# Gather indices of a graph network brought to a fixed tile by SyncE's DMA queue, four groups at a time, in place of POOL copies

## The chip, the cores and the metric

The kernel runs on one core of a Trainium2 chip. The metric is the device time of one execution in microseconds. Five engines work side by side, each through its own list of instructions, and meet at semaphores: PE (matrix products), ACT and DVE (element-wise work), POOL (element-wise work and here the issuing of gathers), and SP (SyncE, which here only waits and issues DMAs).

## The reference

50,000 nodes with 128 features each and 50,000 edges (`src`, `dst`, sorted by `dst`) go through four graph layers. Each layer's output is added to its input and normalised:

```python
x = _layernorm(x + gnn0(x, edges))   # relu(LN(mlp((1+eps)*x + sum of x[src] per dst) + x))
x = _layernorm(x + gnn1(x, edges))   # two graph convolutions, 128 -> 256 -> 128, degree-normalised
x = _layernorm(x + gnn2(x, edges))   # relu(0.9 * propagated x + 0.1 * x)
x = _layernorm(x + gnn3(x, edges))   # per edge: alpha * x[src] @ weight of its relation, summed per dst
```

Every layer needs `x[src]`: for each edge, the row of its source node. These rows are fetched by an indirect DMA (a gather), 128 rows at a time, with one index per partition.

## The kernel before, in words

**Tiling.** Edges and nodes are both cut into 98 groups (`NG`) of 4 tiles (`G`) of 128 rows. The index list lies in SBUF as `src_idx`, 128 partitions by 392 columns: column 4q+t holds the 128 indices of tile t of group q. The kernel gives every gather its index column at a fixed address: inside a loop that is a column of a small tile, described below.

**Stages.** Five stages gather, one after another, with a barrier and the clearing of the stage's semaphores between them (`phase`, line 93 in the profile): `gin_layer`, `gcn_hidden`, `propagate` with the prefix `gcn2_`, `propagate` with the prefix `appnp_`, and `messages`. A sixth, `collect`, gathers nothing. The profile prints the tiles of the third stage as `gcn_` too; its gathers read `yz_t`, its POOL work lies from 1422 to 1938 us. Between the stages stand blocks for unsorted graphs (`general_sums`), which are passed over on this input.

**Loops.** `sweep` runs a stage on one engine: steps 0 to 9 (`HEAD`) are written out, then a hardware loop of 11 rounds with 8 steps each (`UNROLL`), then the tail. In step s an engine works on group s minus a lag, which makes a software pipeline. The step's place in the ring (m, or u) is known when the code is written; s itself is a register inside the loop.

**POOL's list, per step.** `fill_ring` first waits for a free ring slot (`sums_ready` of group s-6; the ring has 8 slots of 4 tiles, in `messages` 4 slots and a wait for `turned` of group s-4), then calls `idx_gather` (line 405 in the profile), which issues four gathers for group s. In steps 0 to 9 these take their index column from `src_idx`; in the loop they take it from the small tile `idx` (`sidx` in `messages`), 128 by 32, which has one fixed place for each of the 8 groups of a round. Every second step POOL copies the next two groups' indices, 8 columns, from `src_idx` to `idx` (line 399) and waits for its own copy before the next gather. In `messages` POOL also adds two 128x1024 halves per step (line 1350).

**PE, ACT, DVE.** PE sums the gathered rows of group s-2 in step s by products with selection matrices (`window_sums`, lines 435 and 439), once group s has landed. In `propagate` ACT scales the residual rows of group s-2 (`xr`, line 1166), then the sums of s-3 (`v`, line 1175), and normalises; DVE mixes and takes statistics.

**SyncE.** Its queue loads the rows of each group in order: `xin` in `gin_layer`, `yin` in `gcn_hidden`, `yin` (line 1111) and, in `gcn2_`, also `rin` (line 1113) in `propagate`. Eight groups are held, and a load waits until the group eight back has been used (line 1110: `sums_ready`). In `messages` SyncE stores the result of group s-7 (`mo`, line 1324).

Of the kernel before, what the change touches and what calls it, by code (L numbers as in the profile page):

```python
# [6 lines left out]
I32 = mybir.dt.int32  # L7
# [5 lines left out]
P = 128  # L13
G = 4
WIN = 3
RING = 8
UNROLL = 8
HEAD = 10
# [5 lines left out]
def build(nc, x, src, dst, ea1, ea2, etype, eps, W1, b1, W2, b2, gamma, beta,  # L24
# [42 lines left out]
    with ExitStack() as whole:  # L67
# [36 lines left out]
        src_idx = hold("src_idx", [P, NT + G * 2], I32)  # L104
# [303 lines left out]

# [219 lines left out]
        def gin_layer():  # L628
          W = D + 1
          with ExitStack() as ctx:  # L630
# [5 lines left out]
            def ps(name, shape):  # L636
# [19 lines left out]
            (ring_ones, idx_in, turn, weight_set, sel_ready, sums_ready, agg_ready, deg_ready, degs, zT_turned, zT_ready,  # L656
             h_done, hT_ready, r_done, stat, rs_ready, nm_ready, xn_ready, mix, y_ready, x_tail, sdeg_ready,
             dinv_ready) = (sem("gin_" + n) for n in (
                "ring_ones", "idx_in", "turn", "weight_set", "sel_ready", "sums_ready", "agg_ready", "deg_ready", "degs",
                "zT_turned", "zT_ready", "h_done", "hT_ready", "r_done", "stat", "rs_ready", "nm_ready", "xn_ready",  # L660
                "mix", "y_ready", "x_tail", "sdeg_ready", "dinv_ready"))
            gathered = landed
            x_in = [sem(f"gin_x_in{i}") for i in range(RING)]
# [12 lines left out]
            @block.sync  # L676
            def _(sp):
                def step(s, m, on):
                    if on(LOAD):
                        q, slot = s - LOAD, (m - LOAD) % RING  # L680
                        if on(LOAD + RING):
                            sp.wait_ge(mix, 3 * (q - RING) + 3)
                        if isinstance(q, int) and q == NG - 1:
                            sp.dma_start(xin[:, slot, 0:FULL, :], grouped(x, q, FULL * P)).then_inc(x_in[slot], 16)
                            sp.dma_start(xin[0:REST, slot, FULL, :], x[(q * G + FULL) * P:N, :]).then_inc(x_tail, 16)
                        else:
                            sp.dma_start(xin[:, slot, :, :], grouped(x, q)).then_inc(x_in[slot], 16)
                sweep(step, LOAD)(sp)

# [206 lines left out]
        def gcn_hidden():  # L896
          with ExitStack() as ctx:
# [5 lines left out]
            def ps(name, shape):  # L903
# [14 lines left out]
            (idx_in, turn, sel_ready, sums_ready, own_ready, a_ready, aT_turned, aT_ready, h_done, hT_ready, z_done,  # L918
             y_ready) = (sem("gcn_" + n) for n in (
                "idx_in", "turn", "sel_ready", "sums_ready", "own_ready", "a_ready", "aT_turned", "aT_ready",  # L920
                "h_done", "hT_ready", "z_done", "y_ready"))
            gathered = landed
            y_in = [sem(f"gcn_y_in{i}") for i in range(RING)]
# [5 lines left out]
            @block.sync  # L929
            def _(sp):  # L930
                def step(s, m, on):
                    if on(LOAD):
# [4 lines left out]
                sweep(step, LOAD)(sp)  # L937

# [123 lines left out]
        def propagate(pre, from_t, res_t, to_t, keep):  # L1062
          bias_form = keep is None
          with ExitStack() as ctx:
# [5 lines left out]
            def ps(name, shape):  # L1070
# [20 lines left out]
            (idx_in, turn, sel_ready, sums_ready, xr_ready, v_ready, mix, stat, rs_ready, nm_ready, y_ready,  # L1091
             scale_ready) = (sem(pre + n) for n in (
                "idx_in", "turn", "sel_ready", "sums_ready", "xr_ready", "v_ready", "mix", "stat",
                "rs_ready", "nm_ready", "y_ready", "scale_ready"))
            gathered = landed
            y_in = [sem(f"{pre}y_in{i}") for i in range(RING)]
# [7 lines left out]
            def _(sp):  # L1104
                def step(s, m, on):
                    if on(LOAD):
# [7 lines left out]
                sweep(step, LOAD)(sp)  # L1114

# [140 lines left out]
        def messages():  # L1256
          SLOTS = 4
          with ExitStack() as ctx:
# [5 lines left out]
            def ps(name, shape):  # L1264
# [31 lines left out]
            (w_in, consts, dve_step, r_turned, r_copied, r_hid, r_alpha, folded, idx_in, turn, passed, hot_ready,  # L1296
             turned, xT_ready, hotT_ready, coef_done, coef_ready, rel_done, acc) = (sem("msg_" + n) for n in (
                "w_in", "consts", "dve_step", "r_turned", "r_copied", "r_hid", "r_alpha", "folded", "idx_in",
                "turn", "passed", "hot_ready", "turned", "xT_ready", "hotT_ready", "coef_done", "coef_ready",
                "rel_done", "acc"))  # L1300
            turned_hot, scaled, rested, final = (sem("msg_" + n) for n in ("turned_hot", "scaled", "rested", "final"))
            m_out = [sem(f"msg_out{i}") for i in range(2)]
            src_in, r_in = landed[:SLOTS], landed[SLOTS]
# [5 lines left out]
            def _(sp):  # L1309
# [10 lines left out]
                def step(s, m, on):  # L1320
                    if on(STORE):
# [3 lines left out]
                sweep(step, STORE)(sp)  # L1325
                for b in range(2):
# [394 lines left out]
```

## Time and profile before

| | before |
|---|---|
| runs | 3763.75, 3758.79, 3762.98 us; median 3762.98 |
| profiled execution | 3756.05 us, of which 3754.3 us span |
| busy: PE, DVE, ACT, POOL | 3102.9, 2600.6, 2446.0, 2579.9 us |
| gathers on POOL | 5 stages x 392 |
| index copies on POOL | 5 stages x 45 |
| TensorE clock granted, mean | 0.936 of full speed |

The profile is one execution, taken by the hardware. Busy time is summed per engine; an idle stretch carries the name of what ended it, and "issue" means that nothing the profile shows was waited for. In the rows on stages, each engine's busy us is followed by its number of instructions; after the five engines stand the granted clock, the mean busy share of the 16 DMA engines and GB/s. All times in the rows below are microseconds from the start of the span unless marked ns.

### The profile page before, as it was taken

How to read it: one execution, taken by the hardware profiler on the slowest of the kernel's cores; microseconds unless marked ns; L12 is line 12 of the kernel's file. 1: busy time of each engine (PE TensorE's matmuls, PEld its weight loads, DVE VectorE, ACT ScalarE, POOL GpSimd, SP SyncE). 2: the span in 40 equal slices, each digit the busy share in tenths (PEclk: the TensorE clock that was granted, in tenths of full speed). 3: DMA queues.
4: the chain of work that ended last, by engine and by line, in shares of the span. 5: the costliest groups of instructions: out<-in, count | busy, mean ns of one | idle time of the engine just before them, and what ended most of it. 6: DMA issues, size and time to landing. Idle time of an engine off the chain costs nothing. (4 is left out here: it accounts for less than half of the span.)

```text
span 3754.3 us, 93543 instructions
## 1 busy us (share of the span) xinstructions
PE 3102.9 (83%) x18787; PEld 2429.1 (65%) x18788; DVE 2600.6 (69%) x9547; ACT 2446.0 (65%) x7362; POOL 2579.9 (69%) x2512
## 2 busy tenths in 40 slices
PE   0999999949999994776655776749999999979997
PEld 0788888838888884666655666644444444439897
DVE  3588888843344334777765777756888888877888
ACT  0477777746666664777765777765666666645777
POOL 3766676437666636777757777758888888845665
PEclk9999999979999997888978888879999999989999
DMA  2344444334444436666644555532222222226775
GB/s 54 82 118 119 118 118 118 101 95 133 133 133 131 130 90 173 201 202 192 202 134 132 153 148 151 149 103 57 66 62 62 66 62 62 66 68 184 222 222 170
DMA packets 741313, 467.83 MB, mean 125 GB/s; under 512 B 53347, under 2 KB 709518, under 8 KB 741102
## 3 DMA queue, kind: packets, MB, share of 16 engines
q1 hardware_dynamic: 419246, 207.71, 19.5%
q0 software_dynamic: 63296, 129.40, 13.2%
q10 hardware_dynamic: 258560, 128.39, 11.7%
q8 instruction: 73, 1.20, 0.1%
q14 instruction: 138, 1.13, 0.1%
HBM read 311.03 MB, written 154.25 MB: 124 GB/s over the span
## 5 line engine op out<-in xcount | busy, mean ns | idle before, releaser
L1402 PE MATMUL msg_rel<-msg_relw,msg_xsT 128*128 128x512 f32 x1568 | 724.9, 606 | 7.4 <-DVE msg_odd L1502 1.8
L435 PE MATMUL gcn_sums<-gcn_ring,gcn_sel 128*128 x3344 | 520.1, 298 | 241.3 <-ACT gcn_v L1175 74.8
L1447 ACT ACTIVATE msg_parts<-msg_rel,msg_coef 128x128 f32<-128x128 f32 x1568 | 446.9, 368 | 298.1 <-PE msg_rel L1402 298.1
L435 PEld LDWEIGHTS gcn_sums<-gcn_ring,gcn_sel 128*128 128x128 f32 x3344 | 465.4, 208 | 262.8 <-issue 259.2
L1402 PEld LDWEIGHTS msg_rel<-msg_relw,msg_xsT 128*128 128x128 f32 x1568 | 282.4, 190 | 373.6 <-issue 235.6
L405 POOL DMA_INDIRECT gin_ring<-in_x,gin_idx x352 | 392.0, 1114 | 150.4 <-issue 113.3
L473 DVE TENSOR_TENSOR gcn_sel<-dst_win,gcn_line 128x1024 f32<-128x1024 f32 (+1 forms) x222 | 254.0, 1155 | 330.3 <-PE gcn_sums L435 330.3
L435 PE MATMUL appnp_sums<-appnp_ring,appnp_sel 128*128 x1672 | 314.8, 321 | 186.1 <-ACT appnp_v L1175 82.7
L405 POOL DMA_INDIRECT msg_xs<-x_t,msg_sidx x352 | 397.7, 1130 | 94.6 <-issue 94.5
L405 POOL DMA_INDIRECT gcn_ring<-y_t,gcn_idx x352 | 335.8, 954 | 142.5 <-issue 106.1
L405 POOL DMA_INDIRECT gcn_ring<-yz_t,gcn_idx x352 | 350.9, 997 | 101.3 <-issue 92.6
L405 POOL DMA_INDIRECT appnp_ring<-y_t,appnp_idx x352 | 350.9, 997 | 101.3 <-issue 92.6
L435 PEld LDWEIGHTS appnp_sums<-appnp_ring,appnp_sel 128*128 128x128 f32 x1672 | 269.9, 226 | 203.9 <-issue 201.7
L435 PE MATMUL gin_sums<-gin_ring,gin_sel 128*128 x1672 | 260.0, 281 | 52.5 <-DMA gin_ring<-in_x,src_idx 33.5
L435 PE MATMUL col_sums<-col_ring,col_sel 128*128 x1672 | 260.8, 282 | 26.5 <-DVE col_sel L482 12.7
L435 PEld LDWEIGHTS gin_sums<-gin_ring,gin_sel 128*128 128x128 f32 x1672 | 223.6, 194 | 58.7 <-issue 57.7
L1350 POOL TENSOR_TENSOR msg_parts<-msg_parts 128x1024 f32<-128x1024 f32 x98 | 231.7, 2365 | 29.8 <-ACT msg_parts L1447 28.3
L435 PEld LDWEIGHTS col_sums<-col_ring,col_sel 128*128 128x128 f32 x1672 | 226.0, 197 | 30.8 <-issue 30.4
L1498 DVE TENSOR_SCALAR msg_even<-msg_rel,msg_coef 128x128 f32<-128x128 f32 x392 | 134.1, 342 | 151.6 <-PE msg_rel L1402 151.6
L984 PEld LDWEIGHTS gcn_zp<-cw,gcn_hT 128*128 128x128 f32 x1568 | 190.4, 192 | 48.1 <-issue 48.1
L1175 ACT ACTIVATE appnp_v<-appnp_sums,appnp_dscale 128x128 f32<-128x128 f32 x392 | 110.8, 364 | 148.8 <-PE appnp_sums L439 140.3
L1175 ACT ACTIVATE gcn_v<-gcn_sums,gcn_dscale 128x128 f32<-128x128 f32 x392 | 111.0, 365 | 144.2 <-PE gcn_sums L439 128.6
(236 smaller groups left out, 7819.7 us busy)
## 6 DMA issues: line engine op xcount, KB each, us to landing
y_t<-gin_yo ACTq DMA_DIRECT2D x98, 256.0 KB, 2.6
gcn_yin<-y_t SPq DMA_DIRECT2D x98, 256.0 KB, 2.9
yz_t<-gcn_yo ACTq DMA_DIRECT2D x98, 256.0 KB
gcn_yin<-yz_t SPq DMA_DIRECT2D x98, 256.0 KB, 3.1
gcn_rin<-y_t SPq DMA_DIRECT2D x98, 256.0 KB, 3.9
y_t<-gcn_yo ACTq DMA_DIRECT2D x98, 256.0 KB
appnp_yin<-y_t SPq DMA_DIRECT2D x98, 256.0 KB
x_t<-appnp_yo ACTq DMA_DIRECT2D x98, 256.0 KB
```

The source lines that it names most:

```text
L405: nc.gpsimd.indirect_dma_start(out=tabs[0][:, m * G + t, 0:D], out_offset=None, in_=tabs[1][:, :], in_offset=bass.IndirectOffsetOnAxis(ap= ...
L435: ins = nc.tensor.matmul(sums[t], sel[:, i * G + t, :], rows[:, bass.ds(((where[t] + i) & last) * (D + 1), sums[t].shape[-1])], start=(i = ...
L473: return nc.vector.tensor_tensor(sel[:, first:first + n, :], dst_win[:, bass.ds(q * (G * WIN) + first, n)].unsqueeze(2).to_broadcast([P, n ...
L984: ins = nc.tensor.matmul(zp[:, t, :], hT[b][:, h, t * P:(t + 1) * P], cw2[:, h, :], start=(h == 0), stop=(h == H2 - 1))
L1175: nc.scalar.activation(v[b][:, t, :], sums[b][:, t, :], ACT.Copy, scale=dscale[:, bass.ds(q * G + t, 1)]).then_inc(v_ready, 1)
L1350: nc.gpsimd.tensor_tensor(half, half, parts[w][:, 2:4, :, :], ALU.add).then_inc(rested, 1)
L1402: ins = nc.tensor.matmul(rel[t % 2][:, h * B // 2:(h + 1) * B // 2, :].rearrange("p b d -> p (b d)"), xsT[:, c, t * P:(t + 1) * P], relw[: ...
L1447: nc.scalar.activation(parts[c][:, i - DV, t, :], rel[t % 2][:, i, :], ACT.Copy, scale=coef[:, c, t, i:i + 1]).then_inc(scaled, 1)
L1498: ins = nc.vector.tensor_scalar(to, rel[t % 2][:, i, :], coef[:, c, t, i:i + 1], None, ALU.mult)
```

## The change

The copy on POOL is taken out. The index tile `idx` is treated as two halves of four groups each. SyncE's queue fills one half at a time by a DMA from `src_idx` (128 rows of 16 indices), with one semaphore per half. In each round of 8 steps, SyncE waits at place 1 until the four groups that used the second half last have landed (`gathered_up_to`), and fills it for groups s+3 to s+6; at place 5 it does the same for the first half. This stands ahead of the load (in `messages`, the store) of the same step. The first half is filled at step 0. POOL waits for a half's semaphore at places 0 and 4, ahead of its gathers. `src_idx` becomes 8 columns longer, since the last round's DMA reads past the list. At the end SyncE waits for all these DMAs. Each stage has one semaphore more.

```diff
@@ idx_gather
-            if u % 2 == 1 and (not isinstance(q, int) or q == HEAD - 1):
-                to = (u + 1) % UNROLL * G
-                nc.gpsimd.tensor_copy(idx[:, to:to + 2 * G], src_idx[:, bass.ds((q + 1) * G, 2 * G)]).then_inc(idx_in, 2)
-            if not isinstance(q, int) and u % 2 == 0:
-                pool.wait_ge(idx_in, q - (HEAD - 2))
+            place = (u - HEAD) % UNROLL
+            if not isinstance(q, int) and place % HALF == 0:
+                pool.wait_ge(idx_in[place // HALF], (q - place - HEAD) * (16 // UNROLL) + 16)
                 pool.sem_inc(turn, 1)
             for t in range(G):
-                column = src_idx[:, q * G + t:q * G + t + 1] if isinstance(q, int) else idx[:, u * G + t:u * G + t + 1]
+                column = src_idx[:, q * G + t:q * G + t + 1] if isinstance(q, int) else idx[:, place * G + t:place * G + t + 1]
...
+        def bring_idx(sp, s, m, idx, idx_in, slots, ring, turn):
+
+            def half(h, first):
+                sp.dma_start(idx[:, h * HALF * G:(h + 1) * HALF * G],
+                             src_idx[:, bass.ds(first * G, HALF * G)]).then_inc(idx_in[h], 16)
+
+            def gathered_up_to(q, u):
+                for back in range(HALF):
+                    slot = (u - back) % ring
+                    sp.wait_ge(slots[slot], base[slot] + nth(q - back, slot, ring, 16 * G))
+                    sp.sem_inc(turn, 1)
+
+            place = (m - HEAD) % UNROLL
+            if isinstance(s, int):
+                if s == 0:
+                    half(0, HEAD)
+                return
+            if place == 1:
+                gathered_up_to(s - 2, m - 2)
+                half(1, s - 1 + HALF)
+            if place == HALF + 1:
+                gathered_up_to(s - 2, m - 2)
+                half(0, s - 1 + HALF)
+
+        def all_idx(sp, idx_in):
+            loops = (NG - HEAD) // UNROLL
+            sp.wait_ge(idx_in[0], 16 * (loops + 1))
+            sp.wait_ge(idx_in[1], 16 * loops)
...
@@ SyncE's block of each of the five stages
                 def step(s, m, on):
+                    bring_idx(sp, s, m, idx, idx_in, gathered, RING, turn)
                     if on(LOAD):
...
                 sweep(step, LOAD)(sp)
+                all_idx(sp, idx_in)
```

## Rows read from the trace of the kernel before

**Rows 1.** Busy time by stage: stretch, length, PE, PEld, DVE, ACT, POOL, clock, DMA.
```profile
90.00:780.00 690.00, 643.32 (x4710) 548.18 (x4710) 559.19 (x2442) 477.91 (x1170) 445.17 (x431) 0.98 0.39 108
810.00:1412.00 602.00, 585.38 (x4024) 487.20 (x4024) 234.28 (x584) 401.00 (x1069) 371.94 (x426) 0.99 0.44 123
1450.00:1962.00 512.00, 349.33 (x2408) 332.66 (x2408) 386.06 (x1558) 377.05 (x1247) 380.76 (x415) 0.87 0.66 188
2000.00:2517.00 517.00, 359.00 (x2408) 341.64 (x2408) 386.10 (x1558) 379.00 (x1255) 382.93 (x417) 0.86 0.50 142
2565.00:3360.00 795.00, 781.74 (x2183) 355.97 (x2181) 653.96 (x1918) 501.08 (x1814) 665.59 (x506) 1.00 0.23 62
```

**Rows 2.** POOL's waits, whole span: waiting line, releaser: total us, times, longest.
```profile
POOL gin_ring L405 <- PE gin_sums L439: 36.8, 21, 4.2
POOL gcn_ring L405 <- PE gcn_sums L435: 35.7, 38, 1.8
...
POOL appnp_ring L405 <- PE appnp_sums L439: 1.5, 5, 0.3
POOL gcn_ring L405 <- PE gcn_sums L439: 1.5, 5, 0.3
```

**Rows 3.** POOL's groups in gcn2 and appnp: busy us, mean ns | idle before, releasers.
```profile
L405 POOL DMA_INDIRECT gcn_ring<-yz_t,gcn_idx x352 | 350.9, 997 | 101.3 <-issue 92.6 <-POOL gcn_idx L399 7.2 <-PE gcn_sums L439 1.5
L399 POOL COPY gcn_idx<-src_idx 128x8 int32 (+1 forms) x45 | 11.7, 261 | 0.2
...
L405 POOL DMA_INDIRECT appnp_ring<-y_t,appnp_idx x352 | 350.9, 997 | 101.3 <-issue 92.6 <-POOL appnp_idx L399 7.2 <-PE appnp_sums L439 1.5
L399 POOL COPY appnp_idx<-src_idx 128x8 int32 (+1 forms) x45 | 12.5, 277 | 0.2
```

**Rows 4.** POOL's timeline in appnp: start, duration, instruction, [idle before it].
```profile
2204.59 0.95 POOL L405 DMA_INDIRECT appnp_ring<-y_t,appnp_idx  x1 [0.30 <-PE appnp_sums L439]
...
2208.77 0.97 POOL L405 DMA_INDIRECT appnp_ring<-y_t,appnp_idx  x1 [0.30 <-issue]
2209.75 0.19 POOL L399 COPY appnp_idx<-src_idx 128x8 int32 x1
2210.11 0.97 POOL L405 DMA_INDIRECT appnp_ring<-y_t,appnp_idx  x1 [0.17 <-POOL appnp_idx L399]
...
2388.36 1.31 POOL L405 DMA_INDIRECT appnp_ring<-y_t,appnp_idx  x1 [0.17 <-POOL appnp_idx L399]
```

**Rows 5.** POOL's timeline in msg, the additions of three steps and the copy.
```profile
2903.70 2.36 POOL L1350 TENSOR_TENSOR msg_parts<-msg_parts 128x1024 f32<-128x1024 f32 x1
...
2911.97 2.36 POOL L1350 TENSOR_TENSOR msg_parts<-msg_parts 128x1024 f32<-128x1024 f32 x1
2914.26 0.67 POOL L399 COPY msg_sidx<-src_idx 128x8 int32 x1
...
2920.23 2.37 POOL L1350 TENSOR_TENSOR msg_parts<-msg_parts 128x1024 f32<-128x1024 f32 x1
```

**Rows 6.** appnp: PE's waits for gathered rows, then the timeline of ACT and PE.
```profile
PE appnp_sums L435 <- DMA appnp_ring<-y_t,appnp_idx: 22.1, 9, 3.3
...
2203.67 1.26 ACT L1166 ACTIVATE appnp_xr<-appnp_yin,appnp_rscale 128x128 f32<-128x128 f32 x4
...
2206.31 0.80 PE L435 MATMUL appnp_sums<-appnp_ring,appnp_sel 128*128 x4 [1.76 <-DMA appnp_ring<-y_t,appnp_idx]
```

**Rows 7.** SyncE's wait in gcn2; DMA issues with KB each and us to landing.
```profile
SPq L1110 <- PE gcn_sums L439: 342.9, 84, 12.2
...
gcn_rin<-y_t SPq DMA_DIRECT2D x98, 256.0 KB, 3.9
...
cb1c<-in_L_gnn_b SPq DMA_DIRECT2D x2, 0.5 KB, 3.9
```

**Rows 8.** Timeline at the boundary between gcn2 and appnp.
```profile
1965.14 0.38 ACTq L1150 DMA_DIRECT2D y_t<-gcn_yo  x1
1972.67 3.58 SPq L1111 DMA_DIRECT2D appnp_yin<-y_t  x6
```

More of the change, by code:

```diff
@@ L17 @@
 UNROLL = 8
+HALF = UNROLL // 2
 HEAD = 10
@@ L103, in build @@
         dst_win = hold("dst_win", [P, NT * WIN])
-        src_idx = hold("src_idx", [P, NT + G * 2], I32)
+        src_idx = hold("src_idx", [P, NT + G * UNROLL // 2], I32)
         dst_idx = hold("dst_idx", [P, NT], I32)
@@ L655, in gin_layer @@
             rp = [ps(f"rp{i}", [P, G, D]) for i in range(4)]
-            (ring_ones, idx_in, turn, weight_set, sel_ready, sums_ready, agg_ready, deg_ready, degs, zT_turned, zT_ready,
+            (ring_ones, turn, weight_set, sel_ready, sums_ready, agg_ready, deg_ready, degs, zT_turned, zT_ready,
              h_done, hT_ready, r_done, stat, rs_ready, nm_ready, xn_ready, mix, y_ready, x_tail, sdeg_ready,
              dinv_ready) = (sem("gin_" + n) for n in (
-                "ring_ones", "idx_in", "turn", "weight_set", "sel_ready", "sums_ready", "agg_ready", "deg_ready", "degs",
+                "ring_ones", "turn", "weight_set", "sel_ready", "sums_ready", "agg_ready", "deg_ready", "degs",
                 "zT_turned", "zT_ready", "h_done", "hT_ready", "r_done", "stat", "rs_ready", "nm_ready", "xn_ready",
@@ L662, in gin_layer @@
             gathered = landed
+            idx_in = [sem(f"gin_idx_in{i}") for i in range(2)]
             x_in = [sem(f"gin_x_in{i}") for i in range(RING)]
@@ L917, in gcn_hidden @@
             line, line_ready = ps("line", [P, P]), sem("gcn_line_ready")
-            (idx_in, turn, sel_ready, sums_ready, own_ready, a_ready, aT_turned, aT_ready, h_done, hT_ready, z_done,
+            (turn, sel_ready, sums_ready, own_ready, a_ready, aT_turned, aT_ready, h_done, hT_ready, z_done,
              y_ready) = (sem("gcn_" + n) for n in (
-                "idx_in", "turn", "sel_ready", "sums_ready", "own_ready", "a_ready", "aT_turned", "aT_ready",
+                "turn", "sel_ready", "sums_ready", "own_ready", "a_ready", "aT_turned", "aT_ready",
                 "h_done", "hT_ready", "z_done", "y_ready"))
             gathered = landed
+            idx_in = [sem(f"gcn_idx_in{i}") for i in range(2)]
             y_in = [sem(f"gcn_y_in{i}") for i in range(RING)]
@@ L931, in step @@
                 def step(s, m, on):
+                    bring_idx(sp, s, m, idx, idx_in, gathered, RING, turn)
                     if on(LOAD):
@@ L937, in _ @@
                 sweep(step, LOAD)(sp)
+                all_idx(sp, idx_in)
             @block.gpsimd
@@ L1090, in propagate @@
             line, line_ready = ps("line", [P, P]), sem(pre + "line_ready")
-            (idx_in, turn, sel_ready, sums_ready, xr_ready, v_ready, mix, stat, rs_ready, nm_ready, y_ready,
+            (turn, sel_ready, sums_ready, xr_ready, v_ready, mix, stat, rs_ready, nm_ready, y_ready,
              scale_ready) = (sem(pre + n) for n in (
-                "idx_in", "turn", "sel_ready", "sums_ready", "xr_ready", "v_ready", "mix", "stat",
+                "turn", "sel_ready", "sums_ready", "xr_ready", "v_ready", "mix", "stat",
                 "rs_ready", "nm_ready", "y_ready", "scale_ready"))
             gathered = landed
+            idx_in = [sem(f"{pre}idx_in{i}") for i in range(2)]
             y_in = [sem(f"{pre}y_in{i}") for i in range(RING)]
@@ L1105, in step @@
                 def step(s, m, on):
+                    bring_idx(sp, s, m, idx, idx_in, gathered, RING, turn)
                     if on(LOAD):
@@ L1114, in _ @@
                 sweep(step, LOAD)(sp)
+                all_idx(sp, idx_in)
             @block.gpsimd
@@ L1302, in messages @@
             m_out = [sem(f"msg_out{i}") for i in range(2)]
+            idx_in = [sem(f"msg_idx_in{i}") for i in range(2)]
             src_in, r_in = landed[:SLOTS], landed[SLOTS]
@@ L1320, in step @@
                 def step(s, m, on):
+                    bring_idx(sp, s, m, sidx, idx_in, src_in, SLOTS, turn)
                     if on(STORE):
@@ L1325, in _ @@
                 sweep(step, STORE)(sp)
+                all_idx(sp, idx_in)
                 for b in range(2):
```

5 lines of the change are left out of this document (2 added, 3 removed).

## The prediction, made before the changed kernel was run

> **What bounds the kernel now.** I read the profile in this order: the busy table by stage, what POOL waited for, POOL's groups by line, a few microseconds of POOL's own sequence in three stages, and last what PE and SyncE waited for.
>
> The busy table [rows 1] gives the five stages that gather. (The sixth, after 3390 us, gathers nothing and is not touched.) PE is busy 643 of 690 us in the first stage ("gin"), 585 of 602 in the second ("gcn"), and 782 of 795 in the message stage ("msg"). In the third and fourth stage ("gcn2", which the profile also prints as gcn, from about 1422 us, and "appnp") PE is busy only 349 of 512 and 359 of 517 us, ACT and DVE 377 to 386. A busy sum cannot say who leads there, for POOL shows only 381 and 383.
>
> What POOL waited for [rows 2] decides it. In gin and gcn POOL stood waiting for PE's sums, 36.8 and 35.7 us ahead of gathers alone: POOL has time to spare there. In gcn2 and appnp the same wait is 1.5 us in all, 5 times each. So POOL never ran out of free ring slots there: it ran through its own list from first to last, and a stage lasts as long as that list. The idle time in it, 92.6 us of "issue" in each [rows 3], is the fixed 0.30 us that stands between any two gathers [rows 4]. PE's waits in appnp agree: it waited for gathered rows 22.1 us in 9 pieces [rows 6], which a PE with a backlog would not do.
>
> **Part 1: the copy goes from POOL.** There are 45 copies per stage, one in the head and one for each two groups of the loop: (98 - 10) / 2 = 44. What one takes out of POOL's list is read off [rows 4]. The gather at 2208.77 ends at 2209.74, the copy runs from 2209.75 for 0.19, then 0.17 us pass until the gather at 2210.11. Without a copy, gather follows gather after 0.30. The gather behind a copy also takes 0.97 where 0.95 is usual. So a copy costs its own duration + 0.17 + 0.02 - 0.30.
> appnp [rows 3]: 12.5 + 45 x 0.17 + 45 x 0.02 - 45 x 0.30 = 12.5 + 7.6 + 0.9 - 13.5 = 7.5 us. gcn2: 11.7 in place of 12.5, so 6.7 us. Together 14.2: the upper bound.
> The mean copy takes 277 and 261 ns [rows 3], the undisturbed one 190 [rows 4]. The excess is time in which something held the copy up. If whatever holds it up holds up the next gather instead, that part is not saved: 45 x 0.19 + 7.6 + 0.9 - 13.5 = 3.5 us a stage, 7.1 together, the lower bound. The other gathers average 997 ns over an undisturbed 950, so a gather that takes the copy's place would be held up by 45 ns on average: 45 x 0.045 = 2.0 us a stage. That is the nearest row to the question, and I take 14.2 - 4.0 = 10.2, rounded up to 11, because some gathers behind a copy are held up today as well (the one at 2388.36 took 1.31).
> The Trainium skill (GPSIMD Engine Reference, section 1, Specifications) says POOL shares its SBUF interfaces with VectorE, with contention from DVE instructions that have two SBUF inputs; appnp has such DVE instructions in every group. The spread between 190 and 277 ns fits that. By that rule alone the disturbance would pass to the gather and the saving would be the lower bound.
>
> **Where the copy goes and nothing comes back.** In gin and gcn POOL waits for PE, so a shorter list makes a longer wait: 0 us. In msg POOL shows no wait, yet I take 0 as well, from [rows 5]: the 128x1024 additions start at 2903.70, 2911.97 and 2920.23. The first interval holds no copy and is 8.27 us; the second holds one of 0.67 us and is 8.26. A loop whose period doesn't see the copy isn't set by it; PE is busy 782 of 795 us there. The gathers in the copy's interval are merely shorter.
>
> **Part 2: the waits on POOL.** Before, one wait for the copy every two groups; after, one wait for a DMA every four. A wait already satisfied costs nothing that shows: the gather at 2204.59 comes behind the wait for a free slot, and its gap is 0.30 like any other [rows 4].
>
> **Part 3: the index DMA on SyncE's queue.** 1 + 22 per stage, 128 rows of 64 bytes each. No transfer of this form is in the trace. The smallest that is, 0.5 KB, landed in 3.9 us; I bound this one between the 2.0 us that a gather takes to land (ends 2204.29, PE starts at 2206.31 [rows 4, 6]) and 3.9 [rows 7]. What matters is when it is issued. At place 1 and 5 of the loop, in step s, SyncE waits until group s-2 has landed, at a time I call L, and then issues the indices of groups s+3 to s+6. A group takes POOL (350.9 + 101.3 + 12.5) / 88 = 5.28 us [rows 3]. Group s-1 began at L - 2.0; s+3 begins four groups later, at L + 19.1. Landed by L + 4 or 5, the indices are 14 us early. POOL waits for nothing: 0 us.
> In gin SyncE first has to pass the wait for `mix` of group s-11, which DVE gives in its step s-4, when PE has summed about group s-6. POOL may start s+3 only after the sum of s-3: three groups of about 690 / 98 = 7 us early. In msg SyncE first passes the store of group s-8, which leaves three groups of 8.27 us. In gcn SyncE's own waits for ACT lie eight groups back: no loss.
>
> **Part 4: what is queued behind SyncE's new wait.** The loads of `yin` and, in gcn2, `rin` stand behind it. Today SyncE waits 342.9 us in gcn2 for a freed slot [rows 7], so loads run up to seven groups ahead. After the change the load of group s-1 leaves only after L, and those of s, s+1 and s+2 leave right behind it. Who waits: ACT's `xr` of s-1, some 2.6 us before PE's sum of the same group (2203.67 against 2206.31 [rows 6]). PE sums s-1 when s+1 has landed, at L + 15.8; ACT wants `rin` at L + 13.2. It lands 3.9 us after issue [rows 7], with 1 us of issue about L + 5: 8 us of cover, 0 us lost. PE needs `yin` later still. In the other stages this load is smaller or the cover larger.
>
> **Part 5: the edges.** The first half is issued ahead of the stage's loads, about 0.4 us, while PE has to wait for three groups of gathers (15 us) anyway: 0. Each of five stages clears one semaphore more on POOL. From the last store's issue at 1965.14 to the next stage's first load at 1972.67 are 7.5 us for 33 clears, the store's landing and a barrier [rows 8]: between 0 and 7.5 / 33 = 0.23 us a clear. I take 0.1, five times: +0.5 us.
>
> **Sum.** -11 + 0.5 = -10.5 us. The profiled run took 3756.05 us (span 3754.3), so 3745.5 by its own clock; it stood 6.9 us below the median of the runs shown, 3762.98, and the same saving off the median gives 3752.5.
>
> **The rivals.**
> *Part of the cover is false, or another engine leads next* (time within 0.2%, about 3759). PE in appnp waited 22.1 us for rows [rows 6], not in every group, so the loop of PE, ACT and DVE isn't far behind POOL. If it sets the pace at once, or if the saving is the lower bound (7.1 - 0.5 = 6.6 us, 3756.4), less than 7.5 us is gained. Against a loss of all of it: POOL waited only 1.5 us for PE in a whole stage.
> *Slower: the loads of gcn2 come too late.* SyncE now lets four groups' `yin` and `rin` go at once, 8 x 256 KB = 2 MB. The stage moves 188 GB/s at a DMA share of 0.66 [rows 1], so the engines full would move about 285. With about 94 GB/s of that taken by gathers and stores, 2 MB need 11 us. If the engines serve the burst mixed instead of in order, the first load lands with the last, at L + 1 + 11 + its latency, past L + 13.2. From there each microsecond late costs 22 in the stage (twice in each of 11 loops). At 1 us late: 22 - 10.5 = +11.5, 3774.5. For it: today these loads go out one group at a time. Against it: PE and POOL have their own slack of up to three groups, and the first load is first in its queue.
> *The index DMA itself is late.* Here I put only 3 in 100, within the slower case: it needs SyncE 14 us behind. The Trainium skill (DMA: Bandwidth & Descriptors, section on the anatomy of one DMA) gives about 2.0 us fixed for any DMA, ten times the copy; if every one of 110 were exposed, an estimate by that page would be +220 us. The rows leave no place for it.
> *Faster still: msg too.* If POOL's unbroken list sets msg's period after all, each of its copies gives 0.67 + 0.16 + 0.02 - 0.30 = 0.55 us, 45 x 0.55 = 25 us more: 3728. Against it stand the equal intervals of [rows 5].
>
> **How the numbers follow.** Forecast 3752.5 (gain of 7.5 to 15 us): 0.58. Within 0.2%, which is about what a measurement of this kernel can tell from no change (7.5 us): 0.26. Slower: 0.10. Msg too: 0.06. Faster is 0.58 + 0.06 = 0.64. The range leaves out msg's case and most of the slow one: 3744 (the upper bound of the saving and 4 us for the scatter of runs) to 3767.
>
> **What would show it.** Right: no copies on POOL, and in gcn2 and appnp POOL's idle before gathers is 0.30 throughout; gcn2 and appnp each 4 to 7 us shorter from first gather to last; gin, gcn and msg as long as before (msg's interval still 8.27), with POOL's wait for PE longer in gin and gcn. Mean gather near 997 ns: at 1 us and above, the lower bound holds. Wrong: a POOL wait for an index DMA; ACT waiting for `rin` inside gcn2 other than at its start, or POOL's wait for PE's sums well over 1.5 us there; msg shorter.

## The result, and the profile after

The changed kernel took 3720.08 us in the median of 4 runs (3718.38 to 3721.51), the kernel before 3761.92 (4 runs). The ratio is 0.989, 95% interval 0.9878 to 0.9902: 41.8 us faster. The forecast was 3752.5 with a range down to 3744, so the time lies outside the range. The profiled execution took 3718.38 us, 37.7 less than that of before.

Where the time went is read from the last store of each stage. The view is that of a tile's instructions; the two numbers ahead of the last semicolon are the start of the first and of the last one. First the changed kernel:

```profile
L787 ACTq DMA_DIRECT2D y_t<-gin_yo x98: 378/383/461, 147.1 to 782.4; - x98
...
L1029 ACTq DMA_DIRECT2D yz_t<-gcn_yo x98: 378/383/444, 834.3 to 1412.9; - x98
L1187 ACTq DMA_DIRECT2D y_t<-gcn_yo x98: 378/383/451, 1469.9 to 1956.6; - x98
...
L1187 ACTq DMA_DIRECT2D x_t<-appnp_yo x98: 378/383/479, 2012.9 to 2502.8; - x98
...
L1362 SPq DMA_DIRECT2D msg_t<-msg_mo x98: 372/376/401, 2554.1 to 3323.2; - x98
```

and the kernel before:

```profile
L756 ACTq DMA_DIRECT2D y_t<-gin_yo x98: 378/383/453, 148.4 to 785.0; - x98
...
L995 ACTq DMA_DIRECT2D yz_t<-gcn_yo x98: 378/383/401, 836.2 to 1412.5; - x98
L1150 ACTq DMA_DIRECT2D y_t<-gcn_yo x98: 378/384/431, 1468.6 to 1965.1; - x98
...
L1150 ACTq DMA_DIRECT2D x_t<-appnp_yo x98: 378/383/426, 2020.9 to 2518.2; - x98
...
L1324 SPq DMA_DIRECT2D msg_t<-msg_mo x98: 372/372/400, 2569.7 to 3361.6; - x98
```

The differences of these ends give each stage's length:

| stage | before | after | change |
|---|---|---|---|
| gin (to its last store) | 785.0 | 782.4 | -2.6 |
| gcn | 627.5 | 630.5 | +3.0 |
| gcn2 | 552.6 | 543.7 | -8.9 |
| appnp | 553.1 | 546.2 | -6.9 |
| msg | 843.4 | 820.4 | **-23.0** |
| the rest of the span | 392.7 | 393.5 | +0.8 |

gcn2 and appnp became shorter as forecast, by 15.8 us together where 11 was forecast. The message stage, for which I forecast 0, gave 23 us. Its busy times, and POOL's groups, are these (busy table by stage as [rows 1], then groups by line as [rows 3]):

```profile
2550.00:3320.00 770.00, 761.34 (x2182) 362.25 (x2181) 636.82 (x1914) 500.82 (x1812) 612.30 (x461) 1.00 0.24 64
```
```profile
L404 POOL DMA_INDIRECT gin_ring<-in_x,gin_idx x352 | 388.6, 1104 | 193.8 <-PE gin_sums L467 107.2 <-issue 86.6
L404 POOL DMA_INDIRECT msg_xs<-x_t,msg_sidx x352 | 371.7, 1056 | 93.8 <-issue 85.3
L404 POOL DMA_INDIRECT gcn_ring<-yz_t,gcn_idx x352 | 347.9, 988 | 107.3 <-issue 100.9 <-PE gcn_sums L467 6.4
L404 POOL DMA_INDIRECT appnp_ring<-y_t,appnp_idx x352 | 347.7, 988 | 107.3 <-issue 100.6 <-PE appnp_sums L467 6.7
L404 POOL DMA_INDIRECT gcn_ring<-y_t,gcn_idx x352 | 332.0, 943 | 186.2 <-PE gcn_sums L463 95.8 <-issue 90.4
L1389 POOL TENSOR_TENSOR msg_parts<-msg_parts 128x1024 f32<-128x1024 f32 x98 | 230.6, 2353 | 60.6 <-ACT msg_parts L1486 60.5
```

In gin and gcn POOL now waits 107.2 and 95.8 us for PE ahead of gathers, where it waited 36.8 and 35.7 [rows 2]. Most of that growth is a change of name only, for POOL also waited ahead of its copies, and part of what was "issue" is now laid to PE. The idle time as a whole tells what the copies were worth. Before, in gin:

```profile
L405 POOL DMA_INDIRECT gin_ring<-in_x,gin_idx x352 | 392.0, 1114 | 150.4 <-issue 113.3 <-PE gin_sums L439 36.8 <-POOL gin_idx L399 0.3
L399 POOL COPY gin_idx<-src_idx 128x8 int32 (+1 forms) x45 | 19.1, 424 | 22.3 <-PE gin_sums L439 20.9 <-issue 1.2
```

Idle time was 150.4 + 22.3 us and is 193.8, so 21.1 more; the work that fell away is 19.1 us of copies and 3.4 of gathers (392.0 to 388.6). The copies' time went into the wait. In gcn2 and appnp POOL still runs without a pause: the 6.4 and 6.7 us laid to PE are the usual gaps of 0.30 that a semaphore of PE's happened to end in. In msg POOL now waits for ACT ahead of nearly every addition, 60.5 us in all, where it waited hardly at all once the loop was running.

### The profile page after: what moved, and what is told of

It is laid out like the page before. It is cut to its first block and busy times, and to the rows that moved or that the text cites. A ratio compares the mean times of both kernels' runs of the same rounds, so it can differ in the third digit from the quotient of the medians.

```text
span 3716.7 us, 93920 instructions
## 1 busy us (share of the span) xinstructions
PE 3077.5 (83%) x18787; PEld 2436.1 (66%) x18788; DVE 2570.1 (69%) x9547; ACT 2437.6 (66%) x7362; POOL 2459.9 (66%) x2287
## 3 DMA queue, kind: packets, MB, share of 16 engines
q0 software_dynamic: 63296, 129.40, 13.5%
## 5 line engine op out<-in xcount | busy, mean ns | idle before, releaser
L1441 PE MATMUL msg_rel<-msg_relw,msg_xsT 128*128 128x512 f32 x1568 | 704.9, 601 | 4.5 <-DVE msg_odd L1541 4.2
L404 POOL DMA_INDIRECT gin_ring<-in_x,gin_idx x352 | 388.6, 1104 | 193.8 <-PE gin_sums L467 107.2
L404 POOL DMA_INDIRECT gcn_ring<-y_t,gcn_idx x352 | 332.0, 943 | 186.2 <-PE gcn_sums L463 95.8
L404 POOL DMA_INDIRECT msg_xs<-x_t,msg_sidx x352 | 371.7, 1056 | 93.8 <-issue 85.3
L463 PE MATMUL col_sums<-col_ring,col_sel 128*128 x1672 | 262.1, 283 | 25.3 <-DVE col_sel L510 16.8
L1389 POOL TENSOR_TENSOR msg_parts<-msg_parts 128x1024 f32<-128x1024 f32 x98 | 230.6, 2353 | 60.6 <-ACT msg_parts L1486 60.5
```

The lines of the kernel that those rows point to most:

```text
L404: nc.gpsimd.indirect_dma_start(out=tabs[0][:, m * G + t, 0:D], out_offset=None, in_=tabs[1][:, :], in_offset=bass.IndirectOffsetOnAxis(ap= ...
L463: ins = nc.tensor.matmul(sums[t], sel[:, i * G + t, :], rows[:, bass.ds(((where[t] + i) & last) * (D + 1), sums[t].shape[-1])], start=(i = ...
L1389: nc.gpsimd.tensor_tensor(half, half, parts[w][:, 2:4, :, :], ALU.add).then_inc(rested, 1)
L1441: ins = nc.tensor.matmul(rel[t % 2][:, h * B // 2:(h + 1) * B // 2, :].rearrange("p b d -> p (b d)"), xsT[:, c, t * P:(t + 1) * P], relw[: ...
```

## What the message stage does: two positions

Here is one interval of the kernel before in the message stage, where POOL's addition ran from 2903.70 to 2906.06 [rows 5]. DVE's timeline:

```profile
2904.26 0.35 DVE L1498 TENSOR_SCALAR msg_even<-msg_rel,msg_coef 128x128 f32<-128x128 f32 x1 [1.47 <-PE msg_rel L1402]
2904.52 0.34 DVE L1498 TENSOR_SCALAR msg_odd<-msg_rel,msg_coef 128x128 f32<-128x128 f32 x1
2904.78 0.34 DVE L1502 SCALAR_TENSOR_TENSOR msg_even<-msg_rel,msg_coef,msg_even 128x128 f32<-128x128 f32 x1
2905.04 0.34 DVE L1502 SCALAR_TENSOR_TENSOR msg_odd<-msg_rel,msg_coef,msg_odd 128x128 f32<-128x128 f32 x1
2905.30 1.32 DVE L1518 TENSOR_TENSOR msg_mo<-msg_even,msg_odd 128x512 f32<-128x512 f32 x1
```

The four instructions whose first input comes from PSUM ran at their usual 0.34 beside POOL's addition. The fifth reads two tiles in SBUF; it took 1.32, and ends 0.68 (its usual time) behind about 2905.94, just when POOL's addition is done. In the changed kernel (POOL, then DVE):

```profile
2854.13 2.34 POOL L1389 TENSOR_TENSOR msg_parts<-msg_parts 128x1024 f32<-128x1024 f32 x1 [0.39 <-ACT msg_parts L1486]
```
```profile
2856.75 0.69 DVE L1557 TENSOR_TENSOR msg_mo<-msg_even,msg_odd 128x512 f32<-128x512 f32 x1
```

POOL's addition starts as soon as ACT lets it and is over by 2856.47; DVE's addition comes 0.28 later and takes 0.69. I call this the **fast position**, with an interval of 7.95 us, and the other the **slow position**, with 8.27. In the slow one each engine holds the other: POOL's addition makes DVE's late, and DVE's additions stretch POOL's gathers (1.23, 1.32 and 1.33 us where 0.95 is usual), so that POOL's next addition is about a microsecond late again. A gather is stretched when it begins inside one of DVE's additions (2907.75, for one, inside the addition from 2907.58 to 2908.25). One that has begun when an addition starts is not: the gather at 2856.62 of the changed kernel took 0.95, with the addition of 2856.75 inside it.

That DVE is late would not matter if nobody waited for DVE. PE does: it may overwrite a PSUM tile only when DVE has read it (`acc`), and ACT waits for PE in turn. Behind DVE's held addition, PE's weight load and then ACT's last products of the group (kernel before):

```profile
2907.71 0.30 PEld L1402 LDWEIGHTS msg_rel<-msg_relw,msg_xsT 128*128 128x128 f32 x2 [0.89 <-DVE msg_odd L1502]
2909.73 1.14 ACT L1447 ACTIVATE msg_parts<-msg_rel,msg_coef 128x128 f32<-128x128 f32 x4 [0.90 <-PE msg_rel L1402]
```

and the same two places in the changed kernel:

```profile
2858.68 0.45 PEld L1441 LDWEIGHTS msg_rel<-msg_relw,msg_xsT 128*128 128x128 f32 x2 [0.41 <-DVE msg_odd L1541]
2860.86 1.14 ACT L1486 ACTIVATE msg_parts<-msg_rel,msg_coef 128x128 f32<-128x128 f32 x4 [0.58 <-PE msg_rel L1441]
```

ACT's wait is 0.32 us longer, which is the difference of the two intervals (8.27 - 7.95). So that is where the held addition lengthens the group.

The Trainium skill (GPSIMD Engine Reference, section 1, Specifications) says that POOL shares its SBUF interfaces with VectorE and contends with DVE instructions that have two SBUF inputs. The trace agrees: 1.32 us in place of 0.68 for the instruction with two, an unchanged 0.34 for the ones with one operand from PSUM. Its page SBUF — State Buffer (Terms, shared port pair) says how: the ports are locked, exclusively and for the whole instruction, and "the loser fully blocks". The trace agrees within 0.12 us: the addition's usual 0.68, counted from POOL's end at 2906.06, gives 2906.74, and it ended at 2906.62.

**Theory A (interlock):** the copies matter because they throw the loop into the slow position, which then holds itself. **Theory B (list):** POOL's unbroken list sets the interval, and each copy costs its own length. Both give about 23 us: A by some 86 intervals at 0.32 less ten lapses of 0.53 that the changed kernel has at its loop jumps, B as priced in the prediction (25). They part on what few copies do, on where a copy stands, and on moves that leave POOL's list alone.

## The experiments

### msg_only and not_msg: which stages

msg_only keeps the old copies in gin, gcn, gcn2 and appnp; not_msg keeps them in the message stage. A stage that is given one semaphore in place of two takes the old copy and wait on POOL, and SyncE brings it no indices. The diff is against the changed kernel, for one stage:

```diff
-            idx_in = [sem(f"msg_idx_in{i}") for i in range(2)]
+            idx_in = sem("msg_idx_in")
...
+            if not isinstance(idx_in, list):
+                if u % 2 == 1 and (not isinstance(q, int) or q == HEAD - 1):
+                    to = (u + 1) % UNROLL * G
+                    nc.gpsimd.tensor_copy(idx[:, to:to + 2 * G], src_idx[:, bass.ds((q + 1) * G, 2 * G)]).then_inc(idx_in, 2)
...
+                place = u
```

> The DMA scheme in the message stage alone; the other four stages keep POOL's copies. Theory A (interlock): in the kernel before, POOL's 128x1024 addition and DVE's first two-input addition of a group stand in each other's way (that DVE addition takes 1.3 us instead of 0.68), and the copy on POOL brings the two back into that position; without it the interval of a group is 7.95 us instead of 8.27. Theory B (list): POOL's unbroken list sets the interval, and each copy costs its own time. Both expect about 23 us off the kernel before: 3739 us. A expects DVE's addition msg_mo<-msg_even,msg_odd at 0.68 us. If the 23 us came from elsewhere, nothing changes: 3762.

> The DMA scheme in gin, gcn, gcn2 and appnp; the message stage keeps its copies. If the stages add up, 41.8 - 23 = 19 us off the kernel before: 3743 us, with gcn2 and appnp each 9 us shorter from first to last gather and 1 us given back at each stage boundary. The message stage keeps intervals of 8.27 us. If the message stage only gained because its start was moved by what comes ahead of it, it gains here too: 3720.

Measured: msg_only 3730.51 us, ratio 0.9929 (0.9912 to 0.9945), -30 us off the 3760.47 of before beside it. not_msg 3746.92 us, ratio 0.997 (0.9958 to 0.9981), -13.5. Together -43.5 against -41.8 for both. msg_only's message stage is 820.7 us long, not_msg's 843.4, as in the kernels after and before. So the message stage gains by its own copies, not by what comes ahead of it, and it is more than half of the gain. Both totals missed what was expected, msg_only by 7 us more than 23, not_msg by 5 less than 19. The shorter gathers, which came with msg_only and not with not_msg, are worth 6 to 7 us in these profiles (see gcn2 and appnp below). In not_msg gcn2 and appnp are 549.7 and 547.1 us long (-2.9 and -6.0).

### dummy8, dummy2_early, dummy2_late: how many copies, and where

All three are the changed kernel with a copy of 128x8 put back on POOL in the message stage.

```diff
+                        if not isinstance(s, int) and m == 5:
+                            nc.gpsimd.tensor_copy(spare[:], src_idx[:, bass.ds((s + 1) * G, 2 * G)]).then_inc(copied, 8)
+                            pool.wait_ge(copied, s - 5)
+                            pool.sem_inc(turn, 1)
                         idx_gather(pool, s, m, slot, sidx, (xs, x3_t), idx_in, src_in[slot], turn)
```

dummy2_early has `m % 2 == 1` in place of `m == 5` (and the counts that go with it); dummy2_late has the same copies behind `idx_gather`. In one thing these copies are not like the old ones: POOL waits for them at once, whereas it waited for an old copy only ahead of the next step's gathers (the wait stands under `u % 2 == 0`, the copy under `u % 2 == 1`).

> The changed kernel, with one copy of 128x8 on POOL put back into the message stage in every eighth step (11 in all, into a spare tile, waited for like the old one), ahead of the gathers. Theory A (interlock): each copy throws the loop into the slow position, and it stays there until something lets it out, so far more is lost than 11 copies: 10 to 23 us, 3730 to 3743, with the intervals between copies at 8.27. Theory B (list): 11 x 0.55 = 6 us at most, less the 0.4 us that POOL now waits for ACT in each group: 3720 to 3726, with only the intervals that hold a copy longer.

> The changed kernel, with the copy of 128x8 put back into the message stage in every second step (44 in all), ahead of the gathers, where the old one stood. Theory A (interlock): the slow position is taken from the first copy on and held; four times the copies of dummy8 cost no more than dummy8: 3745 to 3752, intervals 8.27 with and without a copy. Theory B (list): four times what 11 copies cost.

> The same 44 copies and waits as dummy2_early, but behind the four gathers and ahead of the 128x1024 addition, where POOL waits for ACT 0.4 us in the changed kernel. Theory A: the copy no longer pushes the gathers into DVE's additions and fits into that wait but for some 0.1 us: the loop stays in the fast position, near 7.95 us an interval, 3720 to 3728. Theory B: POOL's list is as long as in dummy2_early, so the time is that of dummy2_early, 3745 to 3752. Gathers take 952 ns if the presence of a copy in the message stage decides that (6 us more), 944 if not.

| | copies, place | us, median | ratio to before (95%) |
|---|---|---|---|
| changed kernel | none | 3720.08 | 0.989 (0.9878 to 0.9902) |
| dummy8 | 11, ahead of the gathers | 3750.0 | 0.9972 (0.9962 to 0.9982) |
| dummy2_early | 44, ahead of the gathers | 3756.01 | 0.9999 (0.9983 to 1.0016) |
| dummy2_late | 44, behind the gathers | 3725.56 | 0.9928 (0.99 to 0.9956) |

The message stage alone shows it best: 845.7 us with eleven copies, 25.3 more than in the changed kernel; 853.7 with four times as many, only 8.0 more again; and 820.7 with the same 44 behind the gathers, 0.3 more than with none. Theory B can't give either the 25.3 or the 0.3. (Nine of dummy2_late's ten runs took 3722 to 3732 us, one 3767.0; there is no profile of that one.) The first copy of dummy8 at work, DVE's first addition and POOL:

```profile
2607.23 2.35 POOL L1394 TENSOR_TENSOR msg_parts<-msg_parts 128x1024 f32<-128x1024 f32 x1 [0.40 <-ACT msg_parts L1491]
2609.52 0.19 POOL L1386 COPY msg_spare<-src_idx 128x8 int32 x1
...
2610.52 0.98 POOL L404 DMA_INDIRECT msg_xs<-x_t,msg_sidx  x1 [0.81 <-POOL msg_spare L1386]
...
2616.05 2.36 POOL L1394 TENSOR_TENSOR msg_parts<-msg_parts 128x1024 f32<-128x1024 f32 x1
```
```profile
2609.85 0.68 DVE L1562 TENSOR_TENSOR msg_mo<-msg_even,msg_odd 128x512 f32<-128x512 f32 x1
...
2617.86 1.11 DVE L1562 TENSOR_TENSOR msg_mo<-msg_even,msg_odd 128x512 f32<-128x512 f32 x1
```

Ahead of the copy POOL has 0.40 us in hand (its wait for ACT). The copy falls ahead of DVE's addition (2609.85 to 2610.53), the next gather starts at that addition's end, 2610.52, where it would have been about 2609.7, the 0.40 is used up, and POOL's next addition comes 8.82 us behind the last. It meets DVE's first addition, which takes 1.11. From there on every interval without a copy is 8.26 to 8.29. Over the loop, DVE's groups (2600 to 3250) of dummy8 and of dummy2_late:

```profile
L1562 DVE TENSOR_TENSOR msg_mo<-msg_even,msg_odd 128x512 f32<-128x512 f32 x79 | 105.2, 1331 | 0.0
```
```profile
L1562 DVE TENSOR_TENSOR msg_mo<-msg_even,msg_odd 128x512 f32<-128x512 f32 x81 | 55.5, 685 | 0.0
```

Outside the message stage the time of dummy8 rose in gcn2 and appnp (550.2 and 550.5 us), where gathers take 952 ns again; see below. The 5.5 us of dummy2_late are of that kind as well: its gcn2 takes 550.0 us.

Theory A missed in two figures. dummy8 and dummy2_early lie above its ranges (3743 and 3752), and the intervals with a copy are not 8.27 but 8.51 to 8.54, ten of them in dummy8 and 42 in dummy2_early. One of dummy2_early:

```profile
2904.28 2.37 POOL L1394 TENSOR_TENSOR msg_parts<-msg_parts 128x1024 f32<-128x1024 f32 x1
...
2908.06 0.98 POOL L404 DMA_INDIRECT msg_xs<-x_t,msg_sidx  x1 [0.81 <-POOL msg_spare L1386]
...
2912.81 2.36 POOL L1394 TENSOR_TENSOR msg_parts<-msg_parts 128x1024 f32<-128x1024 f32 x1
```

POOL runs without a pause in the slow position, and there each of these copies costs 0.25 us of its own: 2.5 us in dummy8 and 10.5 in dummy2_early, which is the 8.0 between them. To that extent theory B is right. The old copies cost nothing there (8.27 with and without), and the likely reason, not tried by itself, is that wait: 0.81 us lie between this copy and the next gather, 0.16 to 0.17 behind an old one.

### before_shift and after_shift: a move on DVE, and a miss

DVE's three additions come one tile later.

```diff
-                        if on(FINAL) and t < 3:
+                        if on(FINAL) and t > 0:
```

> The kernel before with all its copies; only DVE's three additions of the message stage each come one tile later (after tiles 1, 2, 3 instead of 0, 1, 2). Theory A: DVE's first addition then starts some 1.3 us later, when POOL's addition has ended; it takes 0.68 us in place of 1.3, the interval falls to 7.95 and the time by 20 to 26 us, to 3737, with every copy still there. Theory B: POOL's list is unchanged, and so is the time: 3761.

> The changed kernel with the same shift of DVE's additions. Theory A: the loop is in the fast position already except in its first five steps (8.28 us) and at each of the 10 loop jumps (8.48): at most 5 x 0.33 + 10 x 0.5 = 7 us can be won, 3713 to 3720. Later additions could also delay the store by a tile (about 1 us at the end). Theory B has nothing to say beyond 3720.

Both went the wrong way. before_shift took 3810.64 us, ratio 1.0138 (1.0109 to 1.0167); after_shift 3791.73, ratio 1.0091 (1.0062 to 1.0119). The interval is 8.84 in every step, with copies and without. before_shift, POOL and DVE:

```profile
2908.21 2.71 POOL L1350 TENSOR_TENSOR msg_parts<-msg_parts 128x1024 f32<-128x1024 f32 x1 [1.27 <-ACT msg_parts L1447]
```
```profile
2908.03 0.68 DVE L1518 TENSOR_TENSOR msg_mo<-msg_mo,msg_parts 128x512 f32<-128x512 f32 x1
...
2908.63 2.37 DVE L1486 TENSOR_TENSOR msg_hot<-typ,iota_row 128x64 f32<-128x64 f32 x1
```

I had counted three instructions of DVE with two SBUF inputs, and there is a fourth: the one-hot comparison `msg_hot`, 0.21 us long when nobody is in its way. Behind the moved additions it began 0.42 us into POOL's addition and was held for its whole length: 2.37 us, until 2911.00, while POOL's addition ended at 2910.92. The first addition itself was freed, as theory A had it (0.68 at 2904.15 in that timeline). The mechanism stands; the instruction that it strikes was another. The copies make no difference here (8.84 either way), but POOL waits 1.1 to 1.3 us per interval for ACT, so this pair doesn't part the theories.

### before_shift_hot and after_shift_hot: the move mended

`msg_hot` goes behind tile 1's products as well, for the group one further on than in its old place, so it is no later for its reader than before.

```diff
-                    if on(HOT):
-                        q, b = s - HOT, (m - HOT) % 2
-                        if on(HOT + 2):
...
+                        if t == 1 and on(0):
+                            q, b = s, m % 2
+                            if on(2):
...
```

> The kernel before, all copies kept. DVE's three additions come one tile later, as in before_shift, and its one-hot comparison msg_hot (two inputs in SBUF too) moves from the start of the step to behind tile 1, for the group one further on. Theory A: before_shift was slow because msg_hot took the place of the first addition: it took 2.37 us in place of 0.21, held until POOL's addition ended. With msg_hot moved, no two-input instruction of DVE meets POOL's addition, copies or not: interval 7.95 or a little less, 3728 to 3740. Theory B (POOL's list with its copies sets the pace): 3761.

> The changed kernel with the same two moves on DVE. Theory A: the fast position from the first step on, with no lapse at the loop jumps (8.48 in the changed kernel): 3708 to 3718, a version faster than both. Theory B: 3720.

before_shift_hot, with every copy of the kernel before, took 3728.96 us: ratio 0.9909 (0.9892 to 0.9925), 34 us faster than before without touching POOL's list. after_shift_hot took 3713.99: ratio 0.9869 (0.9852 to 0.9885), faster than both kernels. In before_shift_hot the intervals are 7.94 and 7.95 with a copy and without. POOL, then DVE:

```profile
2849.95 2.71 POOL L1350 TENSOR_TENSOR msg_parts<-msg_parts 128x1024 f32<-128x1024 f32 x1 [0.34 <-ACT msg_parts L1447]
2852.61 0.18 POOL L399 COPY msg_sidx<-src_idx 128x8 int32 x1
...
2857.89 2.71 POOL L1350 TENSOR_TENSOR msg_parts<-msg_parts 128x1024 f32<-128x1024 f32 x1 [0.21 <-ACT msg_parts L1447]
```
```profile
2854.29 0.21 DVE L1503 TENSOR_TENSOR msg_hot<-typ,iota_row 128x64 f32<-128x64 f32 x1
2854.42 0.68 DVE L1518 TENSOR_TENSOR msg_mo<-msg_even,msg_odd 128x512 f32<-128x512 f32 x1
```

POOL waits 0.21 us for ACT where the interval holds a copy and 0.34 where it doesn't: the copy is hidden in a loop whose pace POOL doesn't set. One detail of the expectation was wrong: POOL's addition and a two-input instruction of DVE still meet. DVE's third addition starts 0.17 us ahead of POOL's (2849.78), and POOL's takes 2.71 where 2.35 is usual. But it is POOL that is held there, and POOL has time to spare. The message stage of before_shift_hot is 813.5 us long (2518.5 to 3332.0). The changed kernel's is 820.4; the 7 us between them are the five slow intervals ahead of the loop and a lapse at each loop jump, where `msg_hot` met POOL's addition and took 2.37 us (interval 8.48). That is the 6 us that after_shift_hot gains over the changed kernel.

### prop_old, gin_gcn_old, long_list: the rest

prop_old puts the copies back in gcn2 and appnp alone, gin_gcn_old in gin and gcn alone. long_list is the kernel before with the longer `src_idx`:

```diff
-        src_idx = hold("src_idx", [P, NT + G * 2], I32)
+        src_idx = hold("src_idx", [P, NT + G * UNROLL // 2], I32)
```

> The changed kernel with POOL's copies back in gcn2 and appnp alone. These two stages gained 15.8 us in the profile; the copies were reckoned at 10 to 14 of that, and the 8 ns that every gather became shorter at 6. If the copies account for it: 3731 to 3735 with 944 ns gathers. The message stage stays at 7.95.

> The changed kernel with POOL's copies back in gin and gcn alone, where POOL waits for PE. As predicted for these stages: no change, 3718 to 3722.

> The kernel before, with nothing changed but the 8 more columns of src_idx. A gather on POOL took 952 ns in the kernel before (median) and 944 in the changed one, in stages and steps without any copy too. If the place or length of the tiles in SBUF sets this, the median here is 944, and gcn2 and appnp become 3 us shorter each: 3756. If not, 952 and 3762.

prop_old: 3738.01 us, 3 above the expected range, but its runs spread from 3729.04 to 3744.87; 9 to 25 us above the changed kernel. Its profiled execution (3729.04) has gcn2 and appnp at 551.6 us each against 543.7 and 546.2: 13 us, at the low end of what the runs say. gin_gcn_old: 3717.96 us (3715.95 to 3721.02), the changed kernel's median to 2 us: the copies of gin and gcn cost nothing. long_list: 3761.68 us, ratio 1.0 (0.9991 to 1.001), gathers at 952 ns: the longer list isn't what made them shorter.

## Why the prediction failed, and where it held

**The step that failed** is the one on msg under "Where the copy goes and nothing comes back": msg gains 0, because the interval with a copy is as long as the one without, and "a loop whose period doesn't see the copy isn't set by it". The rows were right (8.27 and 8.26 us [rows 5]) and the inference wrong. The copy didn't lengthen its own interval; it held all intervals in the slow position. What the comparison of neighbours can't show is a position that outlasts its cause, and dummy8 shows just that. I took PE's 782 of 795 us [rows 1] as the bound, but PE is busy 761 of 770 in the changed kernel: a busy share of 98 to 99% stood beside both intervals, and so says nothing of which of them PE could keep. The waits say more: PE itself waited for DVE, longer in the slow position (0.89 against 0.41 above).

Two things in the profile of before spoke against it and weren't used. The first addition of DVE was twice as long as the two others of the same shape (the last fence below), and the loop ran in the fast position once, where DVE had stood still at the loop's entry, and was thrown back by the next copy. POOL's timeline of before shows 2613.50 - 2605.56 = 7.94, then the copy, then 8.83:

```profile
2605.56 2.35 POOL L1350 TENSOR_TENSOR msg_parts<-msg_parts 128x1024 f32<-128x1024 f32 x1 [1.64 <-ACT msg_parts L1447]
...
2613.50 2.34 POOL L1350 TENSOR_TENSOR msg_parts<-msg_parts 128x1024 f32<-128x1024 f32 x1 [0.40 <-ACT msg_parts L1447]
2615.79 0.19 POOL L399 COPY msg_sidx<-src_idx 128x8 int32 x1
...
2622.33 2.36 POOL L1350 TENSOR_TENSOR msg_parts<-msg_parts 128x1024 f32<-128x1024 f32 x1
```
```profile
L1518 DVE TENSOR_TENSOR msg_mo<-msg_mo,msg_parts 128x512 f32<-128x512 f32 x170 | 114.7, 675 | 0.0
...
L1518 DVE TENSOR_TENSOR msg_mo<-msg_even,msg_odd 128x512 f32<-128x512 f32 x85 | 110.3, 1298 | 0.0
```

**The rival "msg too"** had the place and nearly the size (25 us priced, 23 measured; 3728 against 3720.1), with a chance of 0.06, but the wrong mechanism: it is not POOL's list, as dummy2_late and before_shift_hot show.

**gcn2 and appnp.** That POOL's unbroken list sets these two stages held. Forecast: 11 us. Measured by last stores: 15.8 in the changed kernel's profile, 8.9 in not_msg's, 13 between the profiles of prop_old and the changed kernel. Single profiles scatter by some microseconds here, so the better measure is POOL's list, first gather to last, of both stages together in all fourteen profiles, which fall into four groups:

| gcn2 + appnp, us from first gather to last | gathers of 952 ns (median) | gathers of 944 to 947 ns |
|---|---|---|
| copies on POOL | 1028.7, 1033.6, 1036.9, 1031.6 | 1027.0, 1024.5 |
| index DMA | 1017.0, 1019.7, 1015.9, 1018.0 | 1010.2, 1009.5, 1013.4, 1012.9 |

(In order: before, long_list, before_shift, before_shift_hot; msg_only, prop_old; not_msg, dummy8, dummy2_early, dummy2_late; after, after_shift, after_shift_hot, gin_gcn_old.) The means are 1032.7, 1025.8, 1017.7 and 1011.5. So the copies were worth 14.3 to 15.0 us, which is the prediction's upper bound of 14.2, and the gathers that became up to 8 ns shorter 6.2 to 6.9, each give or take two. That agrees with 2 x 392 x 0.008 = 6.3 us, a gain that was not in the sum. The 4.0 us taken off the upper bound, for gathers that would be held up in the copy's place, didn't show, and the step back up from 10.2 to 11 had a reason but no number behind it. not_msg, the kernel nearest to what was forecast (no gain in msg, gathers of 952 ns), gained 13.5 us, inside the 7.5 to 15 of the forecast.

**gin and gcn at 0:** held (medians 2 us apart, gin_gcn_old); POOL's longer waits for PE are where the copies went. The -2.6 and +3.0 in the table of stages nearly cancel.

**The index DMA early enough:** held. No wait of POOL for `idx_in` appears. Each issue takes SyncE's queue 0.50 us, and one landed in 1.9 us (median in msg), the small end of my bounds. The 2.0 us that the prediction takes from the Trainium skill (DMA: Bandwidth & Descriptors, section on the anatomy of one DMA) are stated there for DMAs on POOL's path; on SyncE's queue the measured 1.9 is close to them.

**The loads behind SyncE's wait:** held in effect. The median landing of gcn2's `yin` and `rin` rose from 3.1 and 3.9 us to 5.8 and 5.4, the burst that the slower rival spoke of, but ACT never waits for them once gcn2's loop runs (its waits there are for PE 107.4 us, for its own store 3.9, for DVE 3.0, and 3.0 of "issue"):

```profile
gcn_yin<-yz_t SPq DMA_DIRECT2D x98, 256.0 KB, 5.8
gcn_rin<-y_t SPq DMA_DIRECT2D x98, 256.0 KB, 5.4
```

**The edges:** mis-sized. I took +0.1 us a stage. From the last store's issue to the next stage's first gather on POOL the changed kernel needs 10.4 us between gcn2 and appnp where 9.3 stood before, and 12.0 for 11.1 and 11.2 for 9.8 at the two boundaries ahead of it; ahead of msg 8.1 for 8.0. That is +3.5 us in place of +0.5. The runs narrow it down: it is the stage that ends which decides. Ahead of gcn2, prop_old (new scheme in gcn, old copies in gcn2) needs 11.7 us and gin_gcn_old (the other way round) 9.7. What in the end of such a stage takes the time, the one more semaphore to clear or SyncE's last waits, wasn't tried apart.

## What to carry to other kernels

Where two engines contend for SBUF, a loop can have two periods and stay in either, as this one did: compare an instruction's duration with its twins of the same shape, and look for a single interval of another length, before calling a small instruction free. Equal periods with and without an instruction only show that it doesn't act at once; a few of them put back (dummy8) or the same ones elsewhere (dummy2_late) show what it does. Where one engine has to be held, let it be the one with time to spare. Once such a position is known, order the two-input instructions of DVE so that they don't start inside POOL's long ones: that gave 34 us here without removing a single copy.

## What the hardware showed that I had not expected

A DVE instruction with two SBUF inputs that starts while POOL's 128x1024 addition runs is held to that addition's end, whatever its own length: 0.21 us became 2.37, 0.68 became 1.1 to 1.3. I had read the rule of the Trainium skill (GPSIMD Engine Reference, section 1, Specifications) only as a small stretching of copies, 190 ns against 277 in the rows; as a lock it decides the period of a stage.

The state of such a loop is settled by small events. DVE's stop of 3.47 to 3.7 us at the loop's entry put it into the fast position in both kernels; one copy took it out. In prop_old, whose message stage has the changed kernel's instructions, the additions are 7.95 us apart from the second interval on, ahead of the loop too. Of 19 timed runs of the kernel before in one comparison, three took 3739.13, 3739.78 and 3743.37 us and the others 3754 to 3765. A difference of about 20 us is what staying in the fast position would give; there is no profile of such a run, so that is an inference.

In the four stages ahead of msg the median gather on POOL takes 944 to 947 ns in the kernels without a copy in the message stage and 952 in those with one, also ahead of any copy. The length of `src_idx` is not the cause (long_list), nor are copies in the other stages (msg_only, prop_old and gin_gcn_old have them and show 944 to 947). It stays open.
